# Sparse attention: the channel-swapped projections made from the plain ones by a permutation product

### What is the reference?

```python
def _rope(x, hd):                       # x: [4, 1024, 256], hd = 16
    ...
    x1, x2 = (xh[..., 0::2], xh[..., 1::2])
    out = jnp.stack([x1 * cos - x2 * sin, x1 * sin + x2 * cos], axis=-1)
    return out.reshape(b, s, d)
...
q = _rope(x @ Wq, HD)
k = _rope(x @ Wk, HD)
v = x @ Wv
kb = k[:, :nb * CS].reshape(b, nb, CB, -1) + pe[None, None]
ck = jnp.einsum('bnkd,k->bnd', kb, wk_comp)
...
sc = jnp.einsum('bhsd,bhnd->bhsn', q4, ck4) * SCALE
imp = sc.mean(axis=(1, 2))
_, top_idx = jax.lax.top_k(imp, TOPK)
```

### What was edited?

The swapped weights go. TensorE computes only the plain projection of a round; ScalarE copies it from PSUM to a new SBUF tile `raw`; TensorE multiplies that by a 128x128 permutation matrix, which gives the swapped projection; VectorE multiplies `raw` by `cos` and the swapped one by `sin` as before. TensorE issues the projection of round r ahead of the permutation of round r-1. ScalarE's copy of the stream, which feeds the value projections, is cut in two and put behind its copies of rounds 1 and 3; its eight `k_even_odd` instructions stay where they were in its program, which is now behind all eight copies.

```diff
-    names_w = ("wq", "wqs", "wk", "wks", "wo")
-    w = {n: st.sb(n, [P, C, D]) for n in names_w}
+    names_w = ("wq", "wk", "wo", "swap")
+    w = {n: st.sb(n, [P, P] if n == "swap" else [P, C, D]) for n in names_w}
+    raw = st.sb("rope_raw", [P, 2, W])
...
-                for r in range(8):
+                def projected(r):
                     which, m, t = r // 4, (r // 2) % 2, r % 2
                     if r == 1:
                         pe_.wait_ge(s["pT_moved"], ONE + 3 * NQ * NG * b)
                     if r >= 2:
+                        pe_.wait_ge(s["raw_kept"], ONE + b * 8 + r - 1)
+                    for c in range(C):
+                        mm = pe_.matmul((T_ if r % 2 else S_)[:, 0, :], w[("wq", "wk")[which]][:, c, m * P:(m + 1) * P],
+                                        x(c, t * W, W), start=c == 0, stop=c == C - 1)
+                    mm.then_inc(s["rope_mm"], 1)
+
+                def swapped(r):
+                    pe_.wait_ge(s["raw_kept"], ONE + b * 8 + r + 1)
+                    if r >= 2:
                         pe_.wait_ge(s["ropes"], ONE + b * 8 + r - 1)
-                    for k, name in enumerate((("wq", "wqs"), ("wk", "wks"))[which]):
-                        for c in range(C):
-                            mm = pe_.matmul((T_ if r % 2 else S_)[:, k, :], w[name][:, c, m * P:(m + 1) * P],
-                                            x(c, t * W, W), start=c == 0, stop=c == C - 1)
-                    mm.then_inc(s["rope_mm"], 1)
-
-                pe_.wait_ge(s["x_copied"], ONE + b + 1)
+                    pe_.matmul((T_ if r % 2 else S_)[:, 1, :], w["swap"][:], raw[:, r % 2, :], start=True, stop=True) \
+                        .then_inc(s["swap_mm"], 1)
+
+                for r in range(9):
+                    if r < 8:
+                        projected(r)
+                    if r >= 1:
+                        swapped(r - 1)
+
+                pe_.wait_ge(s["x_copied"], ONE + C * (b + 1))
...
-                act.wait_ge(s["v_mm"], ONE + b * NQ)
-                act.copy(xb[:], xf[:, :, bass.ts(b, S)]).then_inc(s["x_copied"], 1)
+                for r in range(8):
+                    act.wait_ge(s["rope_mm"], ONE + b * 8 + r + 1)
+                    if r >= 2:
+                        act.wait_ge(s["swap_mm"], ONE + b * 8 + r - 1)
+                        act.wait_ge(s["ropec"], ONE + b * 8 + r - 1)
+                    act.copy(raw[:, r % 2, :], (T_ if r % 2 else S_)[:, 0, :]).then_inc(s["raw_kept"], 1)
+                    if r == 1:
+                        act.wait_ge(s["v_mm"], ONE + b * NQ)
+                        act.copy(xb[:, 0, :], xf[:, 0, bass.ts(b, S)]).then_inc(s["x_copied"], 1)
+                    if r == 3:
+                        act.copy(xb[:, 1, :], xf[:, 1, bass.ts(b, S)]).then_inc(s["x_copied"], 1)
...
-                    dve.wait_ge(s["rope_mm"], ONE + b * 8 + r + 1)
+                    dve.wait_ge(s["raw_kept"], ONE + b * 8 + r + 1)
                     dve.wait_ge(s["roped"], ONE + b * 8 + max(r - 1, 0))
-                    dve.tensor_tensor(t1[:, r % 2, :], src[:, 0, :], cos[:, x], ALU.mult).then_inc(s["ropec"], 1)
+                    dve.tensor_tensor(t1[:, r % 2, :], raw[:, r % 2, :], cos[:, x], ALU.mult).then_inc(s["ropec"], 1)
+                    dve.wait_ge(s["swap_mm"], ONE + b * 8 + r + 1)
                     dve.tensor_tensor(t2[:, r % 2, :], src[:, 1, :], sin[:, x], ALU.mult).then_inc(s["ropes"], 1)
...
-        swapped = np.arange(D) ^ 1
-        io["nsa_wqs"], io["nsa_wks"] = io["nsa_wq"][:, :, swapped], io["nsa_wk"][:, :, swapped]
+        io["nsa_swap"] = np.eye(P, dtype=np.float32)[np.arange(P) ^ 1]
```

More of the change, by code:

```diff
@@ L1378, in sparse_attention @@
              "attT_moved wo_done x_added peT_w pe_sum pew0 ones_set carrier").split()
-    s = {n: st.sem(n) for n in names}
+    s = {n: st.sem(n) for n in names + ["raw_kept", "swap_mm"]}
     def head(g, j):
```

### Where does the old version spend its time?

One profiled execution on the slowest core, in us unless ns is written; L12 is line 12 of the kernel. 1 busy time (PEld: TensorE's weight loads), 2 busy tenths in 40 slices (PEclk: granted clock), 3 DMA queues, 4 the chain that ended last, 5 costly groups with the idle time before them and its releaser, 6 DMA issues. The chain is left out here.

```text
span 4876.8 us, 60588 instructions
## 1 busy us (share of the span) xinstructions
PE 3978.9 (82%) x18094; PEld 2724.8 (56%) x18094; DVE 3197.0 (66%) x7291; ACT 1963.3 (40%) x4207; POOL 484.1 (10%) x631
## 2 busy tenths in 40 slices
PE   6566566667667647779999999889998999999999
PEld 3354445445545442436666676734444777777776
DVE  4999999999999965966666665634445333333333
ACT  5344444444444314854444444455653111111112
POOL 1111111111111111010000000001111000000000
PEclk7666666666666658998989898999999999999999
DMA  0000000000000001010000000000003000000001
GB/s 20 6 8 8 10 7 7 8 10 7 8 7 10 5 7 68 0 35 1 1 1 1 1 0 1 16 6 1 0 0 130 9 9 1 9 9 9 9 5 65
DMA packets 53168, 62.94 MB, mean 13 GB/s; under 512 B 6335, under 2 KB 34545, under 8 KB 52160
## 3 DMA queue, kind: packets, MB, share of 16 engines
q1 hardware_dynamic: 50816, 58.99, 3.6%
q0 software_dynamic: 1024, 0.28, 0.2%
q10 hardware_dynamic: 1088, 0.84, 0.1%
HBM read 43.29 MB, written 16.25 MB: 12 GB/s over the span
## 5 line engine op out<-in xcount | busy, mean ns | idle before, releaser
L2637 DVE TENSOR_TENSOR mesa_far_products<-mesa_far_products 128x128 f32<-128x128 f32 (+22 forms) x656 | 403.5, 615 | 3.3
L2629 DVE TENSOR_TENSOR mesa_far_products<-mesa_U 128x1760 f32<-128x1760 f32 (+3 forms) x224 | 401.6, 1793 | 0.0
L1779 DVE TENSOR_REDUCE nsa_top<-nsa_scores 128x4 f32<-128x256 f32 (+2 forms) x384 | 181.9, 529 | 209.4 <-PE nsa_scores L1498 209.4
L2120 PE MATMUL mesa_bank<-mesa_v,mesa_weights 128*128 128x16 f32 x1024 | 186.0, 324 | 75.7 <-DVE mesa_weights L2566 57.7
L2069 PE MATMUL mesa_bank<-mesa_kk,all_x 128*128 128x136 f32 x1024 | 212.0, 370 | 43.6 <-issue 36.0
L2120 PEld LDWEIGHTS mesa_bank<-mesa_v,mesa_weights 128*128 128x128 f32 x1024 | 183.8, 273 | 111.3 <-DVE mesa_weights L2566 85.0
L2078 PE MATMUL mesa_bank<-mesa_identity,mesa_k_beta 128*128 128x128 f32 x64 | 21.2, 434 | 272.9 <-ACT mesa_solution L2228 272.9
L2053 PE MATMUL mesa_bank<-mesa_log_f_upto,mesa_after 128*128 128x512 f32 x256 | 223.7, 971 | 4.9 <-ACT all_x L2280 4.6
L2069 PEld LDWEIGHTS mesa_bank<-mesa_kk,all_x 128*128 128x128 f32 x1024 | 192.3, 268 | 63.1 <-issue 61.3
L2280 ACT ACTIVATE all_x<-mesa_bank 128x512 f32<-128x512 f32 x128 | 76.0, 597 | 359.0 <-DVE mesa_weights L2566 319.7
L1528 PE MATMUL nsa_out<-nsa_v_comp_before_tile,nsa_probT 128*128 128x34 f32 x1024 | 204.7, 283 | 2.9 <-ACT nsa_prob_selT L1616 2.9
(11 more groups left out here) (488 smaller groups left out, 9906.8 us busy)
## 6 DMA issues: line engine op xcount, KB each, us to landing
x_out<-all_x SPq DMA_DIRECT2D x16, 512.0 KB, 7.7
all_x<-x_out SPq DMA_DIRECT2D x15, 512.0 KB, 7.6
mesa_x_chunk<-in_x SPq DMA_DIRECT2D x32, 128.0 KB, 2.5
mesa_x_residual<-in_x SPq DMA_DIRECT2D x32, 128.0 KB, 2.6
x_out<-mesa_wo_out SPq DMA_DIRECT2D x32, 128.0 KB, 2.2
x_out<-ffn_x_tile SPq DMA_DIRECT2D x7, 512.0 KB, 3.1
ffn_h_w<-in_h1T SPq DMA_DIRECT2D x3, 1024.0 KB, 11.9
ffn_h_w<-in_h2T SPq DMA_DIRECT2D x3, 1024.0 KB, 14.2
```

What stands on the lines that cost most here:

```text
L1779: dve.tensor_reduce(mx[:, u, r, :], S_[:, :, cols], AX.X, ALU.max).then_inc(s["max_done"], 1)
L2120: mm = pe.matmul(bk[7][:, h * DH:(h + 1) * DH], pm[:, d % 2, j * L:(j + 1) * L], vs[:, u, q, h * DH:(h + 1) * DH], start=d == 0 and j == 0 ...
L2629: a = step(dve.tensor_tensor(far_p[:, 0:rows * size, :].rearrange("p (i j) s -> p i j s", i=rows), U[:, 0:rows, r:DH + 1, :], U[:, r, 0:ro ...
L2637: a = step(dve.tensor_tensor(far_p[:, 0:half * size, :], far_p[:, 0:half * size, :], far_p[:, (left - half) * size:left * size, :], ALU.add))
```

### What were the times without the change?

| | before |
|---|---|
| median of three runs | 4882.15 us |
| profiled execution: own time | 4878.82 us |
| its span | 4876.8 us |
| PE busy | 3978.9 us (82%), 18094 instructions |
| DVE busy | 3197.0 us (66%) |
| ACT busy | 1963.3 us (40%) |
| projections of the rope, first and last start | 2163.3 and 2939 us |
| L1439, one TensorE instruction of 128x512, median | 592 ns, 256 of them |
| granted TensorE clock, 2413 to 2443 us (rope of the second batch) | 0.96 |
| the same, 2443 to 2453 us (behind it) | 0.83 |
| L1574, ScalarE's copy of 128x2048 | 1.90 us, 6.47 us idle before it |

### What happened to the run time?

New time over old: 0.9951, so close to no change.

The changed kernel takes 4855.22 us (median of five runs, 4848.57 to 4856.64), the kernel before 4876.49 us beside it (4869.64 to 4883.08). The ratio is 0.9951 with a 95% interval of 0.9937 to 0.9966, so the change saves 23.9 us (0.0049 of 4876.49; the interval is 16.6 to 30.7 us). The two medians alone differ by 21.3 us. The profiled execution of it took 4848.57 us, 30.3 us less than the profiled one of before.

A forecast was written before the change was run, and what follows sets the result against it. The prediction took TensorE to bound the rope rounds, before and after. Per batch, 6.9 us saved less 0.1, 0.9 and 0.2 us gives 5.7 us, 23 us in four batches: 4859 us, range 4848 to 4872 us.

The forecast's parts named there:

- The work taken off TensorE: Rope rounds: one product of 0.86 us replaces two, so a round needs 2.58 us, a batch 6.9 us less of TensorE.
- the wait of the last permutation: End of the rope rounds: the last permutation waits for ScalarE's last copy, giving back 0.1 us a batch.
- The copy hides behind the next projection: Rope rounds: ScalarE's copy of 512 columns, about 0.7 us, is hidden behind the next projection of 1.72 us.
- the way to the other side: Rope rounds: no overlap, each of 32 pays about 1.1 us; with later value projections about 4893 us; chance of slower 0.03.
- ScalarE's late queue: Behind the rope rounds: eight k_even_odd instructions after all copies, 5.3 us, make value projections resume later, costing 0.9 us a batch.
- VectorE's lag: Behind the rope rounds: VectorE ends about 0.6 us later relative to TensorE and stays just hidden.
- A longer half clock behind the longer pause: After the value projections' pause: the clock may stay low longer, up to 0.5 us more, entered as 0.2 us a batch.
- The net: Per batch: 6.9 - 0.1 - 0.9 - 0.2 = 5.7 us saved, 23 us in four batches.
- What follows is unchanged: The kernel behind this preparation stays unchanged, so no gain or loss is counted there.
- VectorE stays below the round: Rope rounds: VectorE needs three operations of 0.69 us, 2.1 us, below the new round of 2.58 us.

### Why was the prediction right, and where a step of it failed?

The main cause of the measured 0.49% (23.9 us) is that TensorE bounds the eight rope rounds of each batch without a gap, and that each round lost one product of 0.86 us: it went from 3.44 to 2.58 us, 32 times. With the permutation product issued twice the kernel took 4876.77 us against 4878.05 us before, so one product per round is the whole gain; with half of the swapped projection left out of the old kernel, and no other edit, it took 4849.81 us, so the product alone brings it. The forecast of 4859 us (4848 to 4872 us) held. It was counted from 4882.15 us, the median of three runs; from 4876.49 us, that of five, the same 23 us would give 4853 us, and 4855.22 us were measured.

- **The work taken off TensorE, 6.9 us a batch.** Right in the rounds: the distance between starts fell by 0.86 us. The whole rope stretch fell by less, by 6.33 us a batch in batches 2 to 4 (88.16 to 69.18 us in three). Of the 0.54 us missing, 0.09 us are the wait of the last permutation (2434.53 to 2435.48 us is 0.95 us for a product of 0.86 us), forecast as 0.1 us. The other 0.45 us are in the head of the batch: there TensorE returns at half its clock (granted 0.50 from 2413 to 2415 us in the trace before, and from 2413 to 2417 us in the one after), and this head cost 1.91 us before (29.39 us less 32 products of 0.859 us) and 2.36 us after (23.06 us less 24 products and the 0.09 us). The sum had no term for it, and what decides its length isn't settled. It differs between batches of one execution too: with one pair of ScalarE's instructions moved, and the same rope rounds, the stretch took 23.02, 22.41 and 23.02 us in batches 2 to 4.
- **The copy hides behind the next projection.** Right. The copy takes 0.59 us and its landing came before TensorE needed it in all but the last round. Issued straight behind its own projection, the permutation made TensorE wait 0.68 us a round, the round took 3.51 us, and the kernel took 4886.45 us, 8 us more than the kernel before. This was the way to the other side that the prediction named; it priced it at about 11 us more than before.
- **ScalarE's late queue delays the value projections, 0.9 us a batch.** The direction was right; the size failed, and one of two causes was missed. The delay was 0.38 us (they resume 4.34 instead of 3.96 us behind their start). The prediction put the queue at four pairs of 1.33 us, 5.3 us, but that is the duration of a pair and not the distance between starts: the eight `k_even_odd` instructions followed each other every 0.61 us and took 5.09 us, and they began 1.12 us ahead of the first value projection, not about 0.9 us. How much of the delay is the queue's own is seen where VectorE was early: with the permutation issued straight behind its own projection, VectorE's last rotation ended 1.62 us behind the start of the value projections, and they resumed at 4.26 us, so the queue alone costs 0.30 us. The missed cause is VectorE: its last rotation ends 2.60 us behind TensorE's last rope product instead of 2.22 us, since the cosine product of the last round is still to do when the last permutation ends, and ScalarE's last pair needs that rotation. With one pair of the queue moved in front of the last copy, ScalarE idled about 0.5 us ahead of each of the last two pairs, and TensorE resumed at 4.34 us as before. So either cause alone holds nearly all of the delay, and taking away one brings at most 0.08 us. The prediction did count VectorE's lag (0.6 us), but looked for it only at the compressed keys, where it is hidden (2445.96 against 2446.95 us).
- **A longer half clock behind the longer pause, up to 0.5 us, taken as 0.2 us.** It did not come: from the resumption to the block-picking product it is 7.13 us in both kernels (2445.24 to 2452.37, and 2439.82 to 2446.95).
- **The net, 5.7 us a batch.** Measured to the block-picking product in batches 2 to 4: 6.33 - 0.39 = 5.94 us. That this lies so near is in part luck: the queue was put 0.5 us too high, the longer half clock 0.2 us, and the head that was not counted took 0.45 us back. In the first batch the preparation fell by 7.5 us (60.17 to 52.64 us); behind the rope its granted clock was 0.85 and then 0.77 before, 1.00 and then 0.83 after, which no step of the sum had.
- **What follows is unchanged.** The instructions are; their time is not fixed. The slots took 766.9 us in the one trace and 760.3 us in the other, with VectorE at 124 us in every batch of both. Only the repeated runs show that about 24 us and not the 30 us between the two profiled executions is the effect.
- **VectorE stays below the round.** Right: three operations of 0.69 us leave it 0.56 us idle in each round. The Trainium skill, "VectorE: DVE Perf Modes", section "The TRN2 errata — SBUF-src ops pay a fixed extra latency per instruction", gives 691 ns for a float32 tensor_tensor of 512 elements; the trace agrees with a median of 691 ns at L1738.

### What carries over to other kernels?

A product whose result is a permutation of another's can be made from it by one product with a permutation matrix: here that halved the work of the second one, as its contraction took two chunks, and it paid because TensorE bounded the stretch. The price is a trip through SBUF, and it was hidden only with another product issued ahead of the wait; in the same kernel, order alone decided between 24 us gained and 8 us lost. When judging what a longer queue costs, count it by the distance between starts, and then follow its last entry: if that also waits for another engine, the later of the two sets the delay, and shortening the earlier one brings nothing.

### What did the runs show of the hardware?

A shorter pause of TensorE did not save what it seemed to, as the fall of the clock came later. In the kernel before, TensorE pauses 2.04 us in the value projections of the second batch and goes on at a granted clock of 0.76, and 1.00 follows in the selection. With the permutation issued twice it pauses only 1.66 us there and stays at 1.00, but the clock falls in the selection. Windows of the kernel before and then of that one:

```profile
2445.24:2447.00 1.76, 1.76 (x6) 1.48 (x7) 1.73 (x2) 0.72 (x4) 0.00 (x0) 0.76 0.00 0
...
2458.24:2462.00 3.76, 3.76 (x17) 3.07 (x18) 1.64 (x12) 0.00 (x0) 1.49 (x4) 1.00 0.02 4
```

```profile
2447.00:2449.00 2.00, 2.00 (x9) 1.76 (x10) 1.97 (x2) 0.72 (x4) 0.00 (x0) 1.00 0.00 0
...
2459.00:2464.00 5.00, 4.83 (x12) 3.87 (x13) 1.81 (x14) 0.00 (x0) 2.30 (x5) 0.50 0.01 3
```

From the value projections to the block-picking product it took 9.87 us instead of 11.09 us, and from there to the first scores 21.28 us instead of 17.15 us; the third batch is the same within 0.03 us. That the shorter pause is the reason is not shown: after the longer pauses the selection was slow at times too (20.05 us in the first batch of the kernel before, 20.20 us in the third with one pair of ScalarE's instructions moved). So a stretch must be read together with the next one before a gain is booked to it.

At the head of a batch one instruction of 512 float32 columns takes 0.86 us and later 0.43 us, with granted clocks of 0.50 and 1.00, that is 1.2 and 2.4 GHz. The Trainium skill, "TensorE: Matmul & The Clock Gate", section "What's actually happening", says that the gate knows only these two rates; the trace agrees, and its values between them are means over a window that holds both.

The slots of the first three batches, 1360 or 1361 TensorE instructions each, took 184.0 to 193.7 us in the traces of all six kernels, at granted clocks of 0.95 to 0.89. That is about 10 us in a single stretch of a twenty-fifth of the kernel, four tenths of what the whole change brings.
